# Second feed-forward: the router bias enters as a matmul, ScalarE copies the logits, TensorE sums the experts' products

## What was changed

The router's bias of 2048 values is loaded once, 128 values on each of 16 partitions. GpSimd splits it into three bf16 parts in the attention before, three small copies lay the parts out as three rows, and a matmul of a 3 x 128 tile of ones with these rows opens each accumulation of logits. ScalarE copies all logits from PSUM to SBUF; VectorE only compares. At the end, scaled products are added to the bias product in PSUM by matmuls with an identity matrix: all eight of tile 0 (scaled by ScalarE), and the last four of tile 1; the first four of tile 1 stay with VectorE. All products of tile 1 are issued between the identity matmuls of tile 0. In two other parts a semaphore of their own gives way to the engine's common one.

```diff
@@ -758,6 +758,7 @@
 
             def gpsimd(gs):
                 ln_gpsimd(gs, 2)
+                bias_parts_gpsimd(gs)
                 for u in range(EARLY, UNITS):
                     keys_gpsimd(gs, u, True)
                     keys_gpsimd(gs, u, False)
@@ -862,12 +863,19 @@
 
 
 
+        M1_BIAS_SPLIT = sem("m1_bias_split")
+
         def l1_ffn():
             E, O = 8, D
             W = carve(B, 2080, B_WORDS)
             router, expert = W([KB, E * O]), W([KB, E * O])
             take = carve(A, 0, A_WORDS)
-            router_b, expert_b = take([E, O]), take([O], rows=E)
+            RB = ROWS
+            raw_b, rest_b = take([E * O // RB], rows=RB), take([E * O // RB], rows=RB)
+            parts_b = take([3, E * O // RB], BF16, rows=RB)
+            rows_b, ones3 = take([E * O], BF16, rows=3), take([P], BF16, rows=3)
+            expert_b = take([O], rows=E)
+            take.at[0] = 2304
             lg = take([T, E, O])
             small = carve(C, SCR, C_WORDS)
             hi1, lo1 = take([4, O]), take([4, O])
@@ -878,33 +886,42 @@
             c_second, c_top, c = small([T, E]), small([T, E]), small([T, E])
             cT = small([P], rows=E)
             w_in = load(2, sem("m1_weights"), (router, d["m1_router"]), (expert, d["m1_expert"]))
-            b_in = load(2, sem("m1_biases"), (router_b, d["m1_router_b"].rearrange("a (e o) -> a e o", e=E).broadcast_to([P, E, O])),
-                        (expert_b, d["m1_expert_b"].rearrange("a (e o) -> (a e) o", e=E)))
+            b_in = load(2, sem("m1_biases"), (raw_b, d["m1_router_b"].rearrange("a (p n) -> (a p) n", p=RB)),
+                        (expert_b, d["m1_expert_b"].rearrange("a (e o) -> (a e) o", e=E)), order=0.5)
+            rows_in = load(2.5, sem("m1_bias_rows"), *[(rows_b[n:n + 1, :], parts_b[:, n, :]) for n in range(3)])
+            bias_split = M1_BIAS_SPLIT
             LG, EX, BI = 0, 0, 4
             lm, lb, ba = sem("m1_logits"), sem("m1_logits_biased"), sem("m1_biases_added")
             tm, pm, dm, cm = sem("m1_two_largest"), sem("m1_weights_of_two"), sem("m1_less_second"), sem("m1_mix")
             ct, cc, bm, em, xa = sem("m1_mix_transposed"), sem("m1_mix_copied"), sem("m1_mixed_biases"), sem("m1_products"), sem("m1_added")
             PAIRS = E // 2
             HALF = E // 2
+            ON_VECTOR = PAIRS // 2
+
+            def bias_parts(gs):
+
+                eng = gs.eng
+                nc.gpsimd.memset(ones3, 1.0)
+                eng.wait_ge(*b_in)
+                gs.mark(nc.gpsimd.tensor_copy(parts_b[:, 0, :], raw_b))
+                gs.wait()
+                gs.mark(nc.gpsimd.tensor_tensor(rest_b, raw_b, parts_b[:, 0, :], ALU.subtract))
+                gs.wait()
+                gs.mark(nc.gpsimd.tensor_copy(parts_b[:, 1, :], rest_b))
+                gs.wait()
+                nc.gpsimd.tensor_tensor(parts_b[:, 2, :], rest_b, parts_b[:, 1, :], ALU.subtract).then_inc(bias_split, 1)
 
             def vector(vs):
                 eng = vs.eng
                 ln_vector(vs, 3)
-                eng.wait_ge(*b_in)
 
                 def two_largest(t):
 
-                    for n in range(PAIRS + 1):
-                        if n < PAIRS:
-                            pair = slice(2 * n, 2 * n + 2)
-                            eng.wait_ge(lm, t * PAIRS + n + 1)
-                            nc.vector.tensor_tensor(lg[:, t, pair, :], ps[:, LG + n, :].rearrange("p (e o) -> p e o", e=2),
-                                                    router_b[:, pair, :], ALU.add).then_inc(lb, 1)
-                        if n:
-                            eng.wait_ge(lb, t * PAIRS + n)
-                            a, b = (lg[:, t, 2 * n - 2 + e, :] for e in range(2))
-                            nc.vector.tensor_tensor(hi1[:, n - 1, :], a, b, ALU.max)
-                            vs.mark(nc.vector.tensor_tensor(lo1[:, n - 1, :], a, b, ALU.min))
+                    for n in range(PAIRS):
+                        eng.wait_ge(lb, t * PAIRS + n + 1)
+                        a, b = (lg[:, t, 2 * n + e, :] for e in range(2))
+                        nc.vector.tensor_tensor(hi1[:, n, :], a, b, ALU.max)
+                        vs.mark(nc.vector.tensor_tensor(lo1[:, n, :], a, b, ALU.min))
                     vs.wait()
                     h, w = (x.rearrange("p (a b) o -> p a b o", b=2) for x in (hi1, lo1))
                     nc.vector.tensor_tensor(hi2, h[:, :, 0, :], h[:, :, 1, :], ALU.max)
@@ -936,27 +953,14 @@
                     eng.wait_ge(cm, t + 1)
 
                 def add(t):
+                    for e in range(2 * ON_VECTOR if t else 0):
+                        eng.wait_ge(em, t * PAIRS + e // 2 + 1)
+                        vs.mark(nc.vector.scalar_tensor_tensor(x_res[:, t, :], ps[:, EX + e // 2, e % 2 * O:(e % 2 + 1) * O], c[:, t, e:e + 1],
+                                                               x_res[:, t, :], op0=ALU.mult, op1=ALU.add))
+                        vs.wait()
                     eng.wait_ge(bm, t + 1)
                     nc.vector.tensor_tensor(x_res[:, t, :], x_res[:, t, :], ps[:, BI, D:2 * D], ALU.add).then_inc(ba, 1)
                     eng.wait_ge(ba, t + 1)
-                    if t == 0:
-
-                        eng.wait_ge(xa, PAIRS)
-                        vs.mark(nc.vector.tensor_reduce(m1[:, 0, :], lg[:, 0, :, :].rearrange("p e o -> p o e"), axis=AX.X, op=ALU.add))
-                        vs.wait()
-                        vs.mark(nc.vector.tensor_tensor(x_res[:, 0, :], x_res[:, 0, :], m1[:, 0, :], ALU.add))
-                        return
-                    for n in range(PAIRS):
-                        vs.wait()
-                        eng.wait_ge(em, t * PAIRS + n + 1)
-                        for e in range(2):
-                            i = nc.vector.scalar_tensor_tensor(x_res[:, t, :], ps[:, EX + n % PAIRS, e * O:(e + 1) * O],
-                                                               c[:, t, 2 * n + e:2 * n + e + 1], x_res[:, t, :], op0=ALU.mult, op1=ALU.add)
-                            if e == 0:
-                                vs.mark(i)
-                                vs.wait()
-                        i.then_inc(xa, 1)
-                        eng.wait_ge(xa, t * PAIRS + n + 1)
 
                 values_vector(vs)
                 two_largest(0)
...
@@ -980,6 +983,10 @@
             def scalar(ss):
                 eng = ss.eng
                 ln_scalar(eng, 3)
+                for n in range(T * PAIRS):
+                    eng.wait_ge(lm, n + 1)
+                    t, pair = divmod(n, PAIRS)
+                    nc.scalar.activation(lg[:, t, 2 * pair:2 * pair + 2, :].rearrange("p e o -> p (e o)"), ps[:, LG + pair, :], ACT.Copy).then_inc(lb, 1)
                 for t in range(T):
                     if t:
                         for n in range(CTILES // VFILL):
@@ -991,14 +998,12 @@
                     eng.wait_ge(ct, t + 1)
                     after(eng, bm, t)
                     nc.scalar.activation(cT, ps[0:E, BI, 0:P], ACT.Copy).then_inc(cc, 1)
-                    if t == 0:
-
-                        for n in range(PAIRS):
-                            eng.wait_ge(em, n + 1)
-                            for e in range(2):
-                                last = nc.scalar.activation(lg[:, 0, 2 * n + e, :], ps[:, EX + n, e * O:(e + 1) * O], ACT.Copy,
-                                                            scale=c[:, 0, 2 * n + e:2 * n + e + 1])
-                            last.then_inc(xa, 1)
+                    for n in range(ON_VECTOR if t else 0, PAIRS):
+                        eng.wait_ge(em, t * PAIRS + n + 1)
+                        for e in range(2):
+                            last = nc.scalar.activation(lg[:, t, 2 * n + e, :], ps[:, EX + n, e * O:(e + 1) * O], ACT.Copy,
+                                                        scale=c[:, t, 2 * n + e:2 * n + e + 1])
+                        last.then_inc(xa, 1)
 
             def tensor(ts):
                 eng = ts.eng
@@ -1006,11 +1011,12 @@
                 ln_tensor(eng, 3)
                 eng.wait_ge(*w_in)
                 eng.wait_ge(*b_in)
+                eng.wait_ge(*rows_in)
                 xnT_ready(eng, 3)
 
                 def products(n):
                     t, pair = divmod(n, PAIRS)
-                    after(eng, lb, T * PAIRS - PAIRS + n % PAIRS + 1)
+                    eng.wait_ge(lb, T * PAIRS - PAIRS + n % PAIRS + 1)
                     after(eng, xa, n - PAIRS + 1)
                     for kb in range(KB):
                         m = nc.tensor.matmul(ps[:, EX + n % PAIRS, :], xnT[:, kb, t * P:(t + 1) * P], expert[:, kb, pair * BANK:(pair + 1) * BANK],
@@ -1020,9 +1026,10 @@
                 for t in range(T):
                     for n in range(PAIRS):
                         after(eng, lb, (t - 1) * PAIRS + n + 1)
+                        nc.tensor.matmul(ps[:, LG + n, :], ones3, rows_b[:, n * BANK:(n + 1) * BANK], start=True, stop=False)
```

(37 more changed lines are left out.)

## The computation

```python
def _L1_ffn_ref(hidden_states, router_w, router_b, expert_w, expert_b):
    B, S, H = hidden_states.shape      # H = O = 256, E = 8, TOP_K = 2
    E, O, _ = expert_w.shape
    T = B * S
    h = hidden_states.reshape(T, H)
    logits = (h @ router_w.T + router_b).reshape(T, O, E)
    probs = jax.nn.softmax(logits.astype(jnp.float32), axis=-1)
    w, sel = jax.lax.top_k(probs, TOP_K)
    w = w / jnp.sum(w, axis=-1, keepdims=True)
    t_idx = jnp.arange(T)[:, None, None]
    c = jnp.zeros((T, E), dtype=h.dtype).at[t_idx, sel].add(w)
    expert_out = jnp.einsum('th,eoh->teo', h, expert_w) + expert_b[None, :, :]
    final = jnp.einsum('te,teo->to', c, expert_out)
    return final.reshape(B, S, O)
...
x = x + _L1_ffn_ref(_layernorm(x, axis=-1), L1_ffn_router_w, L1_ffn_router_b, L1_ffn_expert_w, L1_ffn_expert_b)
```

## Where the time went without the edit

| | before |
|---|---|
| three timed runs | 630.03 us median (625.13 to 641.6) |
| profiled execution's own time | 618.44 us |
| span of its slowest core | 616.7 us (cores: 609.7 to 616.7) |
| busy: PE, DVE, ACT, POOL | 477.2, 409.1, 301.1, 200.3 us |
| the chain that ended last: DVE, PE, ACT, POOL | 45%, 37%, 5%, 4% |
| the changed part, in the timeline | from x final at 187.9 us to x final at 246.2 us |

### Its profile

How to read it: one execution, slowest core, us unless ns; L and a number is a source line. 1 busy time by engine, 2 the same in 40 slices (tenths; PEclk the granted TensorE clock), 3 DMA queues, 4 the chain that set the end, 5 groups by cost and what they waited for, 6 DMA issues and landing times.

```text
span 616.7 us, 9830 instructions; the slowest of 8 cores (609.7 to 616.7 us)
## 1 busy us (share of the span) xinstructions
PE 477.2 (77%) x3791; PEld 343.7 (56%) x3791; DVE 409.1 (66%) x775; ACT 301.1 (49%) x601; POOL 200.3 (32%) x208
## 2 busy tenths in 40 slices
PE   2698579998866927367887787679898989957996
PEld 1354468877753312225555555436664958946885
DVE  2563567765626999369999998286952326325996
ACT  2354324633310022169999999546665345313441
POOL 2000526532200350012232223077866320023772
PEclk9999689999857978659999999589999999986998
DMA  8980000008500000890000000000007003000000
GB/s 226 272 270 1 1 0 1 2 1 267 214 0 1 0 1 0 282 335 7 2 2 2 3 3 2 0 0 1 2 18 273 1 18 136 2 1 0 2 0 18
DMA packets 6981, 36.45 MB, mean 59 GB/s; under 512 B 2101, under 2 KB 3173, under 8 KB 4888
## 3 DMA queue, kind: packets, MB, share of 16 engines
q1 hardware_dynamic: 6936, 35.83, 18.1%
HBM read 35.57 MB, written 0.26 MB: 58 GB/s over the span
## 4 chain that ended last, share of the span: by engine, by line
DVE 45%; PE 37%; ACT 5%; POOL 4%; issue 4%; DMA 3%; SPq 1%; DVEq 0%; POOLq 0%; ACTq 0%
DVE arena_c L1364 11%; PE ps L363 5%; DVE arena_a L1319 4%; DMA arena_c<-in_a_bv 3%; PE ps L1155 3%; DVE arena_c_r L536 2%; PE ps L2071 2%; PE ps L2078 2%; PE ps L2033 2%; PE ps L1227 2%; DVE xn L168 2%; PE ps L629 2%; DVE arena_c L1366 1%; PE ps L1024 1%; DVE arena_a L929 1%
## 5 line engine op out<-in xcount | busy, mean ns | idle before, releaser
L1412 ACT ACTIVATE arena_a<-ps,arena_c 128x1024 f32<-128x1024 f32 x64 | 77.1, 1205 | 9.2 <-DVE arena_c L1366 7.6
L1364 DVE TENSOR_REDUCE arena_c<-ps 128x1 f32<-128x1024 f32 x64 | 75.1, 1208 | 4.2 <-PE ps L1456 4.1
L363 PE MATMUL ps<-arena_c_r 128*128 128x256 f32 (+1 forms) x378 | 69.4, 326 | 0.9 <-DVE arena_c_r L536 0.9
L1319 POOL TENSOR_SCALAR arena_a<-arena_a 128x1024 f32<-128x1024 f32 x32 | 33.5, 1045 | 103.2 <-ACT arena_a L1412 103.2
L1456 PE MATMUL ps<-arena_c 128*128 128x512 bf16 x128 | 41.4, 410 | 27.0 <-ACT arena_a L1412 25.8
L363 PEld LDWEIGHTS ps<-arena_c_r 128*128 128x128 f32 x378 | 54.4, 203 | 6.1 <-DVE arena_c_r L536 1.1
L149 POOL TENSOR_SCALAR var_e<-bn_mv 128x2 f32<-128x2 f32 x8 | 1.5, 191 | 158.5 <-DVE bn_mv L161 158.5
L1466 PEld LDWEIGHTS ps<-ident_hf,arena_a 128*128 128x128 f16 x512 | 31.6, 101 | 25.6 <-issue 22.7
L1466 PE MATMUL ps<-ident_hf,arena_a 128*128 128x128 f16 x512 | 41.0, 225 | 2.7 <-ACT arena_c L1327 2.7
L1327 ACT ACTIVATE arena_c<-ps 128x512 f32<-128x512 f32 x64 | 38.0, 594 | 4.4 <-PE ps L1466 4.4
L1319 DVE TENSOR_SCALAR arena_a<-arena_a 128x1024 f32<-128x1024 f32 x32 | 33.9, 1059 | 0.0
(11 more groups left out here) (313 smaller groups left out, 1147.6 us busy)
## 6 DMA issues: line engine op xcount, KB each, us to landing
arena_a<-in_m_wa SPq DMA_DIRECT2D x1, 2176.0 KB, 11.1
arena_a<-in_m_wb SPq DMA_DIRECT2D x1, 2176.0 KB, 16.9
arena_b<-in_m_w SPq DMA_DIRECT2D x1, 2176.0 KB, 9.1
ctxT<-in_ctxT SPq DMA_DIRECT2D x1, 2048.0 KB, 11.7
arena_a<-in_m_wa SPq DMA_DIRECT2D x1, 2048.0 KB, 21.9
arena_a<-in_m_wb SPq DMA_DIRECT2D x1, 2048.0 KB, 29.1
arena_a<-in_m_w SPq DMA_DIRECT2D x1, 2048.0 KB, 32.0
arena_a<-in_ctx SPq DMA_DIRECT2D x1, 2048.0 KB, 10.6
```

The costliest lines, as they stand in the source:

```text
L363: m = nc.tensor.matmul(to, a, b, start=start and n == 0, stop=stop and n == 2, **kw)
L1319: engine.tensor_scalar(x, x, LEVELS, MAGIC_LOW, ALU.mult, ALU.add).then_inc(nm[share], 1)
L1364: vs.mark(nc.vector.tensor_reduce(mx[:, m1 % 2, half:half + 1], score(m1, half), axis=AX.X, op=ALU.max))
L1412: nc.scalar.activation(part(n, half, ex), score(n, half), ACT.Exp, scale=sq[:, j, h:h + 1], bias=bias[:, n % 2:n % 2 + 1], accum_out=sums[ ...
```

## Timing with the edit

New time over old: 1.0091, so slower.

| | before | after |
|---|---|---|
| median of 20 runs | 624.41 us (620.89 to 641.6) | 629.58 us (625.58 to 645.57) |
| ratio, after to before | | 1.0091, 95% interval 1.0076 to 1.0106 |
| profiled execution's own time | 618.44 us | 631.5 us |
| spans of the cores | 609.7 to 616.7 us | 617.1 to 629.7 us |
| chain that ended last: PE, DVE | 37%, 45% | 47%, 36% |

What follows compares the result with a forecast made beforehand. VectorE was taken to bound the kernel where the change acts; 0.9 us net gained by tile 1, then a longer TensorE closing chain, summed to 1.5 us slower (0.2%): 631.0 us, between 625 and 637.

Steps and rivals of the forecast that it cites:

- c 0.9 us earlier: Second feed-forward, from the logits to c: additions leaving VectorE give back about 1.2 us, 0.9 net.
- closing chain: End of the second feed-forward: TensorE's products and identity matmuls, from c at 230.3 us to the end at 247.9, against 246.2.
- VectorE's saving of 6 us: Closing part: VectorE loses the 3.65 us reduction and four of eight additions; some 6 us saved turn into a TensorE wait.
- The stretch at the low clock: Closing part, TensorE at clock 0.50: one product and a pair of identity matmuls take 5.0 us.
- the stretch at the full clock: Closing part, until tile 0 is released at 243.2 us: two products and three identity pairs take 6.2 us.
- the ends: Closing part: transposing, copying and bias product 1.7 us first; last product, tile 1's transpose, copies and last identities 4.5 us.
- Top of the part: Logits of tile 0: each bias matmul 0.25 us, logits 1.0 us later, tile 0 loses about 0.3 us in all.
- Tile 1 and the net at c: Tile 1's logits: four 0.6 us additions leave VectorE, two ran beside GpSimd's subtractions; about 1.2 of 2.4 us return, 0.9 net.
- The attention before: Attention ahead of the second feed-forward: bias splitting and small copies end long before 193 us; the removed broadcast bias was no wait.
- GpSimd waiting for the biases: Attention before: biases landing only with the weights make GpSimd's keys 14 us late, kernel 644 us; slower by over 2%: 0.03.

## Review

### Why the prediction had the direction and range, and not the size

The prediction was 631.0 us. Its own terms add up to an end at 247.7 us (it writes 247.9), 1.5 us later than before, which on 630.03 us gives 631.5; the chance of less than 2% either way was put at 0.95. Measured were 629.58 us, inside its range of 625 to 637. That this lies so close to 631.0 is luck: the kernel before came to 624.41 us over 20 runs and not to 630.03, and the change costs 0.91% (0.76 to 1.06), 5.7 us: the forecast side, and nearly four times the size.

**The main cause.** The change moves the sums of the closing part to TensorE where TensorE's clock is low: this is 3.5 of the 6.2 us by which attention and feed-forward grew, from 107.6 to 113.8. The rest is the bias part, which delays TensorE's clock or TensorE itself: in the kernel after mostly as a wait for the context in the attention before, and, when that wait is taken away, as a later clock at the logits. Each half is shown by a kernel of its own. The sums on TensorE alone, with the bias left on VectorE, made the two parts together 111.1 us on the undisturbed cores, those not held at a clock of 0.81 (total ratio 1.0061, interval 1.0001 to 1.012). The bias part alone, with the sums left on VectorE, made them 110.7 us (total 1.010, 1.0036 to 1.0163).

On the profiled cores the whole can be added up against the forecast. Forecast were c 0.9 us earlier and a closing chain 2.4 us longer, 1.5 in all. Measured were c 0.76 later and the chain 3.78 longer, together 4.5 us in the feed-forward, and another 1.8 in the attention before, which was forecast at nothing.

**Closing chain: mechanism right, size short.** The prediction said that VectorE's saving of 6 us turns into a wait for TensorE, which starts its chain at a clock of 0.50. The trace shows the waits, 7.54 and 2.39 us, and a clock of 0.51 up to 240.5 us. From c of tile 0 to the end it forecast 17.4 us by its terms; the profiled core took 252.40 - 233.27 = 19.1, against 246.42 - 231.07 = 15.4 before. The stretch at the low clock was forecast well: 5.0 us for the first pair and the first product, 240.54 - 235.37 = 5.2 measured. So was the stretch at the full clock, 6.2 us forecast and 246.83 - 240.54 = 6.3 measured. Short were the ends: c to the first identity matmul 1.7 forecast and 235.37 - 233.27 = 2.1 measured, and from tile 0's release to the end 4.5 against 252.40 - 246.83 = 5.6, as copies, the bias product and the steps between engines were priced too low. With 16 idle matmuls in the gap ahead of it the clock stayed at 2.4 GHz through the same chain on five of eight cores, and the median feed-forward was 59.7 us instead of 62.9. The Trainium skill, "TensorE: Matmul & The Clock Gate", in its part on the clock gate, puts it as throttled by default and released by activity; the trace agrees, 0.51 after 7.9 us of waiting and 1.00 with the gap filled.

**Top of the part: mis-sized.** The prediction gave a bias matmul 0.25 us and the first tile a loss of 0.3 in all. A pair of logits takes 2.23 us against 1.72, so 0.51 each and 2.0 for tile 0. On two cores whose clock fell at the same time in the part, VectorE starts its wide comparisons 17.1 us after the part's start with the bias part alone and 16.0 before, a loss of 1.2 us and not 0.3. On the profiled cores it is 17.8 against 15.9, since the clock there also rose 1.7 us later. With a 128-row matmul in its place a pair took 1.93 us: 0.21 was a fair price for a full matmul, and the 3-row one costs 0.3 more.

**Tile 1 and the net at c: the gain right, the net wrong.** It said that two of the four additions of tile 1 that leave VectorE had run beside GpSimd's subtractions and give nothing back, so that 1.2 us come back of 2.4, and 0.9 net. The 1.2 were measured: from the wide comparisons of one tile to those of the next it takes 11.58 us instead of 12.76. The comparisons do stand still beside GpSimd after the change, 2.57 us each for two of them and 0.42 for the rest. But the net is nothing where the clock is the same (c at 43.1 us from the part's start in both kernels), as the top had lost 1.2, and c comes 0.8 us later on the profiled core, where the clock rose later. The Trainium skill, "SBUF — State Buffer", section "SBUF: two separate sides", says that a VectorE instruction with two SBUF inputs and a GpSimd one that reads SBUF exclude each other for a whole instruction; the trace agrees, the 2.57 us are the length of a GpSimd subtraction.

**The attention before: missed.** The prediction said that splitting, copies and the missing megabyte of broadcast bias were no wait, and looked for danger only in GpSimd waiting for the biases. The biases arrived in time. What had moved was the order of the large loads: building the feed-forward first put 4 MB of weights ahead of the 2 MB of context, which landed 21.3 us after its issue instead of 10.6, and TensorE waited 1.85 us for it on the profiled core; the attention took 51.0 us instead of 49.2. Yet the total doesn't gain when this is put right: with the context first again the attention was back at 49.1 to 49.5 us on all cores, but the feed-forward rose from a median of 62.9 us to 64.1, both together came to 113.2, and the total was as high as before (1.0094, 1.0054 to 1.0134).

**The clock at the logits: missed.** It took that wait's place. Around the start of the part, where TensorE has little to do, the clock falls to 0.50, and at the logits it comes back. With the 3-row matmuls it was back 11.4 to 11.8 us after the part's start on every undisturbed core where it had fallen up to 1.58 us after that start, about 3 us later than on cores without these matmuls, and early where it had fallen later. In the kernel after it fell at 2.0 to 3.2 us on the six cores that had waited in the attention, and came back early on them. With the old order of loads it fell at 1.2 to 1.8 us, and the feed-forward with only the bias part took 61.2 to 61.4 us on three undisturbed cores and 58.5 on the fourth. With the eight matmuls left out it was 57.9 and 58.1 us and the total 0.9999 of the kernel before (0.9944 to 1.0055); with matmuls of 128 rows in their place the clock rose early at the logits on all four undisturbed cores, the feed-forward took 59.9 to 60.6 us, and the total was 0.9972 (0.9922 to 1.0023). Where the clock rises at the logits and in the closing part when it did before the change, the bias part costs nothing, because the late logits are paid back by the additions that VectorE no longer makes.

**What stays open.** Why the moment of the fall decides, and why 3-row matmuls change what it decides, is seen and not explained; nor is it explained when the clock of the closing part rises late, which came alone on one core of the kernel with only the bias part, and that core took 61.3 us. Nor is it known what sets the fall: in that kernel two cores whose attention took 50.6 and 53.2 us still had it at 1.3 and 1.4 us. It isn't known whether the change makes the dips in the last attention more frequent: 95 to 99 us on six of its eight cores, and 89.6 to 91.3 on all sixteen of two traces of the kernel before.

### What to carry to other kernels

Price work that moves from a busy engine to TensorE at the clock that TensorE has when the work arrives. If the result is awaited there, what the other engine saves can come back as a wait, as it did here: fill the gap ahead of it, or leave the work where it is. Don't take a matmul with a few rows for a small one: look at what it does to the distance of its neighbours and to the clock. To see what an edit costs by itself, compare cores whose clock fell and rose at the same times, and ask apart from that whether the edit moves the clock. After any edit that changes the order in which parts are built, compare the order of the large loads, also in parts that the edit doesn't touch.

### What the runs showed of the hardware

- A bf16 matmul of 3 x 512 between float32 matmuls of 128 x 512 lengthened their sequence by 0.51 us; one of 128 x 512 by 0.21 us, both at a granted clock of 1.00.
- With the 3-row matmuls in front of the logits, TensorE's clock was back at 1.00 late, 11.4 to 11.8 us after the part's start, on 17 undisturbed cores, although TensorE was busy for 4.09 of 4.20 us on one of them; with 128-row ones, or none, it was late on no undisturbed core.
- The 17 are exactly the cores where the clock had fallen up to 1.58 us after the part's start; on 19 others, where it had fallen at 1.59 us or later, it was back early. So the feed-forward of one and the same kernel took 58.5 us on one core and 61.3 on another.
- In some traces cores stood at a clock of 0.81 through the two parts, which lengthened them together by some 6 us (112.9 to 113.7 on six cores against 107.0 and 107.6 on the other two, in one trace of the kernel without bias matmuls). The Trainium skill, "TensorE: Matmul & The Clock Gate", names such a state, 13/16 of the clock under dense matmuls on several cores, for a whole die of four. 13/16 is 0.81, and the level agrees; that a whole die has it doesn't hold here, as six of eight cores had it in this trace, so that one die was split.
